# Two edge stages that walk the sorted edges in halves of 256 places by a list

**Profile.** How to read it: one execution, slowest core, us unless ns; L and a number is a source line. 1 busy time by engine, 2 the same in 40 slices (tenths; PEclk the granted TensorE clock), 3 DMA queues, 4 the chain that set the end, 5 groups by cost and what they waited for, 6 DMA issues and landing times. The chain is left out here.

```text
span 6999.3 us, 68755 instructions
## 1 busy us (share of the span) xinstructions
PE 4163.2 (59%) x17043; PEld 3009.6 (43%) x17043; DVE 3432.7 (49%) x8398; ACT 1922.4 (27%) x5018; POOL 3723.8 (53%) x3581
## 2 busy tenths in 40 slices
PE   0061466666666595477765844665459946786527
PEld 0031344444444474235554732443248834554415
DVE  6931577777777412536563035632441126553461
ACT  0000465556555121013442210000112212443201
POOL 0677677777776266017772735777014434776200
PEclk9985677777777698789885977777769977998659
DMA  1020344444444275133345413336026633334400
GB/s 40 3 69 3 109 131 130 130 132 136 129 129 108 78 214 150 72 139 102 103 103 56 123 49 99 104 105 94 17 76 189 189 110 86 101 101 82 41 22 18
DMA packets 390973, 677.40 MB, mean 97 GB/s; under 512 B 127989, under 2 KB 257180, under 8 KB 387124
## 3 DMA queue, kind: packets, MB, share of 16 engines
q0 software_dynamic: 188992, 431.92, 25.4%
q1 hardware_dynamic: 201638, 241.74, 10.6%
HBM read 591.29 MB, written 81.90 MB: 96 GB/s over the span
## 5 line engine op out<-in xcount | busy, mean ns | idle before, releaser
L1425 POOL DMA_INDIRECT g1e_got<-g_table,g1e_rc x496 | 487.1, 982 | 445.9 <-DMA g1e_rc<-rec_dst 295.0
L1666 POOL DMA_INDIRECT g0e_got<-g_table,g0e_rc x496 | 601.2, 1212 | 217.6 <-issue 140.2
L1425 POOL DMA_INDIRECT g3e_got<-g_table,g3e_rc x496 | 500.6, 1009 | 285.4 <-issue 142.8
L1668 POOL DMA_INDIRECT g0e_keyed<-g_keys,g0e_rc x496 | 540.2, 1089 | 156.5 <-issue 139.1
L1425 POOL DMA_INDIRECT g2e_got<-g_table,g2e_rc x496 | 478.0, 964 | 261.0 <-issue 144.2
L257 POOL DMA_INDIRECT rec_dst<-bydst_rc,bydst_sloti x391 | 394.0, 1008 | 294.5 <-DVEq L449 175.7
L1492 PE MATMUL g2e_pa<-g2e_got,g2e_placew 128*125 128x256 f32 x992 | 350.7, 516 | 311.6 <-issue 161.3
L1705 ACT ACTIVATE g0e_spaced<-g0e_spread 125x512 bf16<-125x512 f32 x992 | 499.1, 625 | 21.8 <-PE g0e_spread L1741 19.7
L2611 PE MATMUL f_p<-f_w2s,f_hid 128*128 128x256 f32 (+1 forms) x2176 | 493.1, 383 | 12.6 <-ACT f_hid L2631 1.7
L2600 PE MATMUL f_p<-f_xt,f_w1s 128*128 128x256 f32 (+1 forms) x2176 | 490.1, 382 | 12.8 <-DMA f_b2s<-in_L_ffn_b 7.2
L2631 ACT ACTIVATE f_hid<-f_p,f_b1s 128x256 f32<-128x256 f32 (+1 forms) x544 | 256.9, 472 | 805.5 <-PE f_p L2600 805.5
(11 more groups left out here) (652 smaller groups left out, 8137.0 us busy)
## 6 DMA issues: line engine op xcount, KB each, us to landing
f_w1s<-in_L_ffn_W SPq DMA_DIRECT2D x32, 1024.0 KB, 5.7
f_w2s<-in_L_ffn_W SPq DMA_DIRECT2D x32, 1024.0 KB, 7.6
g_table<-g1t_out SPq DMA_DIRECT2D x25, 1000.0 KB
f_w1s<-in_L_ffn_w SPq DMA_DIRECT2D x40, 512.0 KB
f_w2s<-in_L_ffn_w SPq DMA_DIRECT2D x40, 512.0 KB
f_results<-f_y SPq DMA_DIRECT2D x72, 256.0 KB, 2.2
f_b2s<-in_L_ffn_b SPq DMA_DIRECT2D x80, 128.0 KB, 6.9
f_rows<-XN SPq DMA_DIRECT2D x3, 3125.0 KB
```

Source lines behind the costliest of these rows:

```text
L1425: pool.indirect_dma_start(got[:, g % GOTS, j, :], None, table, bass.IndirectOffsetOnAxis(rc[:, g * GT + j, idx:idx + 1], 0))\
L1666: pool.indirect_dma_start(got[:, s, j, :], None, table, bass.IndirectOffsetOnAxis(rc[:, sl, j, R_IDX:R_IDX + 1], 0)).then_inc(got_in[s], 16)
L1668: pool.indirect_dma_start(keyed[:, s, j, :], None, keys, bass.IndirectOffsetOnAxis(rc[:, sl, j, R_KEY:R_KEY + 1], 0)).then_inc(got_in[s], 16)
```

**Timings so far.**

- median of three runs: 7004.78 us
- the profiled execution's own time: 7001.34 us
- its span: 6999.3 us
- granted TensorE clock, mean of the span: 0.798
- busy share PE / DVE / ACT / POOL: 59% / 49% / 27% / 53%
- busy from 3090 to 3743 us (relation stage): PE, DVE, ACT, POOL: 450.62, 380.37, 277.90, 487.11 us
- busy from 4240 to 4890 us (weighted-sum stage): the same: 364.18, 302.00, 12.98, 478.04 us
- busy from 5840 to 6550 us (attention stage): the same: 515.25, 315.44, 292.77, 500.61 us

**Reference program.**

```python
dst = minimum((3125 * uniform(50000) ** 2).astype(int32), 49999)   # low nodes have most edges
...
# layer 1, relation: mean over (relation, destination), then one weight per relation
seg = edge_type * N + dst
sums = segment_sum(x[src] * edge_weight[:, None], seg, R * N)
h = sums / maximum(segment_sum(ones, seg, R * N), 1.0)[:, None]
out = einsum('rnc,rco->no', h.reshape(R, N, C), weight) + x @ root + bias
...
# layer 2, weighted sum
agg = segment_sum(edge_vals[:, None] * x[edge_src], edge_dst, num_segments=N)
...
# layer 3, attention: weights from exp(leaky_relu(s_i + t_j)), summed by source over the edges and loops
```

**Patch.** For the relation and the weighted-sum stage the list is walked in halves of 256 places. The sort makes a list of the halves that hold edges (at least one for each tile): the tile of each and where it lies. The edge stage loads the records half by half by this list, 220 transfers in place of 4, and has 110 groups of two halves in place of 124 groups; each half has its own sum on TensorE and its own add on VectorE. In all three stages the one-hot has five buffers in place of four and is made four groups ahead in place of three, and TensorE multiplies a group's one-hot and rows before the spread of two groups later in place of after it.

```diff
+HALF = GE // 2
+HALVES = E // HALF + NT
+HALVES += -HALVES % 2
...
+class Halves:
+    def __init__(self, R):
+        self.rec, self.words, self.loc = R.rec_dst, REC, R_LOC
+        self.units, self.grain = HALVES * HALF // 128, HALF
+        self.tile_of, self.at = R.half_tile, R.half_at
...
 # sort_stage, VectorE, after the slots are made
+                if b.halves is not None:
+                    tiles_of, places = b.halves
+                    dve.memset(moved[:, 0, :], 0.0)
+                    dve.tensor_copy(moved[:, 1, :], gid[:, 0:HALVES])
+                    dve.drain()
+                    for tile in range(NT - 1):
+                        past = half[:, 1, tile:tile + 1]
+                        dve.tensor_scalar(moved[:, 2, :], gid[:, 0:HALVES], past, half[:, 2, tile:tile + 1],
+                                          ALU.is_ge, ALU.mult)
+                        dve.scalar_tensor_tensor(out=moved[:, 0, :], in0=gid[:, 0:HALVES], scalar=past, in1=moved[:, 0, :],
+                                                 op0=ALU.is_ge, op1=ALU.add)
+                        dve.drain()
+                        dve.tensor_tensor(moved[:, 1, :], moved[:, 1, :], moved[:, 2, :], ALU.add)
+                        dve.drain()
+                    dve.tensor_copy(tiles_of[:, :], moved[:, 0, :])
+                    dve.tensor_copy(places[:, :], moved[:, 1, :])
...
 # edge_stage
-    PART = -(-groups // PARTS)
-    turns, adds = (2, 4) if side is None else (1, 2)
+    halves = isinstance(b, Halves)
+    PART = RUN if halves else -(-groups // PARTS)
+    parts = -(-groups // PART)
+    turns, adds, ahead = 1, 2, 5
...
-            place = sb("place", [128, 4, GT, P], BF16)
+            place = sb("place", [128, ahead, GT, P], BF16)
...
 # SyncE
-            for c in range(PARTS):
+            if halves:
+                at_reg = sp.alloc_register(f"{name}_at")
+                for x in range(groups * sums):
+                    sp.reg_load(at_reg, b.at[0:1, x:x + 1])
+                    of = sp.snap(at_reg, min_val=0, max_val=NG * GE // HALF - 1)
+                    sp.dma_start(rc[:, x * each:(x + 1) * each, :], view[:, ds(of * each, each), :])\
+                        .then_inc(rec_in[x // sums // PART], 16)
+            for c in range(0 if halves else parts):
                 at = slice(c * PART * GT, min(b.units, (c + 1) * PART * GT))
                 sp.dma_start(rc[:, at, :], view[:, at, :]).then_inc(rec_in[c], 16)
             if side is not None:
                 side.sync(sp)
...
 # TensorE: this block (the sum of group n) now stands before the spread of group n + 2, not after it
+                g = n
+                if g >= 0:
+                    pe.wait_ge(weighed, g + 1)
+                    pe.wait_ge(*fetched(g))
+                    for j in range(GT):
...
 # VectorE
-            for n in range(-3, groups + 1):
+            for n in range(1 - ahead, groups + 1):
...
-                g = n + 3
+                g = n + ahead - 1
...
-                advance(own)
+                if n >= -3:
+                    advance(own)
...
-            relation_graph_layer(nc, R, a, by_dst)
+            relation_graph_layer(nc, R, a, Halves(R))
...
-            isomorphism_graph_layer(nc, R, a, by_dst)
+            isomorphism_graph_layer(nc, R, a, Halves(R))
```

More of the change, by code:

```diff
@@ L69, in __init__ @@
         self.tile_dst = sb("tile_dst", [128, NG], I32)
+        self.half_tile = sb("half_tile", [128, HALVES], I32)
+        self.half_at = sb("half_at", [128, HALVES], I32)
         self.tile_src = sb("tile_src", [128, NG], I32)
@@ L227, in __init__ @@
         self.sent = 0
+        self.halves = None
     def open(self, nc, ctx):
@@ L283, in sort_stage @@
         tot = sb("tot", [128, NT])
+        half = sb("half", [128, 3, NT])
+        halfi = sb("halfi", [128, NT], I32)
+        moved = sb("moved", [128, 3, HALVES])
         grp = sb("grp", [128, NT])
@@ L401, in _ @@
                 dve.drain()
+                if b.halves is not None:
+                    dve.tensor_scalar(halfi[:, :], tot[:, :], float(HALF - 1), None, ALU.add)
+                    dve.drain()
+                    dve.tensor_scalar(halfi[:, :], halfi[:, :], HALF.bit_length() - 1, None, ALU.arith_shift_right)
+                    dve.drain()
+                    dve.tensor_scalar(half[:, 0, :], halfi[:, :], 1.0, None, ALU.max)
+                    dve.drain()
+                    dve.tensor_tensor_scan(half[:, 1, :], one[:, :], half[:, 0, :], 0.0, ALU.mult, ALU.add)
+                    dve.scalar_tensor_tensor(out=half[:, 2, :], in0=grp[:, :], scalar=2.0, in1=half[:, 0, :],
+                                             op0=ALU.mult, op1=ALU.subtract)
                 dve.tensor_tensor_scan(endg[:, :], one[:, :], grp[:, :], 0.0, ALU.mult, ALU.add)
@@ L623 @@
 PARTS = 4
+RUN = 5
 def advance(program):
@@ L1367, in edge_stage, with part_in @@
     wide = table.shape[1]
-    PART = -(-groups // PARTS)
-    turns, adds = (2, 4) if side is None else (1, 2)
+    halves = isinstance(b, Halves)
+    PART = RUN if halves else -(-groups // PARTS)
+    parts = -(-groups // PART)
+    def part_in(c):
+        return rec_in[c], 16 * sums * len(range(c * PART, min(groups, (c + 1) * PART))) if halves else 16
+    turns, adds, ahead = 1, 2, 5
     with ExitStack() as ctx:
@@ L1395, in edge_stage @@
         pa = [ctx.enter_context(nc.psum_tensor(f"{name}_pa{k}", [P, 512], F32)) for k in range(adds)]
-        rec_in = [sem(f"rec_in{k}") for k in range(PARTS)]
+        rec_in = [sem(f"rec_in{k}") for k in range(parts)]
         got_in = [sem(f"got_in{k}") for k in range(GOTS)]
@@ L1407, in _ @@
         def _(sp):
-            view = b.rec[0:b.units * 128, :].rearrange("(p u) r -> p u r", p=128)
-            for c in range(PARTS):
+            view = b.rec[0:(NU if halves else b.units) * 128, :].rearrange("(p u) r -> p u r", p=128)
+            if halves:
[6 more added lines that the diff above has]
+            for c in range(0 if halves else parts):
                 at = slice(c * PART * GT, min(b.units, (c + 1) * PART * GT))
@@ L1413, in _ @@
                 side.sync(sp)
-            for c in range(PARTS):
-                sp.wait_ge(rec_in[c], 16)
+            for c in range(parts):
+                sp.wait_ge(*part_in(c))
         @block.gpsimd
@@ L1420, in _ @@
                 if g % PART == 0:
-                    pool.wait_ge(rec_in[g // PART], 16)
+                    pool.wait_ge(*part_in(g // PART))
                 if g >= GOTS:
@@ L1443, in _ @@
                     for j in range(GT):
-                        act.activation(placew[:, g % 3, j, :], place[:, g % 4, j, :], ACT.Copy, scale=weights[:, g % 4, j:j + 1])
+                        act.activation(placew[:, g % 3, j, :], place[:, g % ahead, j, :], ACT.Copy, scale=weights[:, g % 4, j:j + 1])
                     act.drain().then_inc(weighed, 1)
@@ L1466, in _ @@
                     for j in range(GT):
-                        last = pe.transpose(pt[g % turns][:, j * 128:(j + 1) * 128], place[:, g % 4, j, :], identb[:, :])
+                        last = pe.transpose(pt[g % turns][:, j * 128:(j + 1) * 128], place[:, g % ahead, j, :], identb[:, :])
                     last.then_inc(turned, 1)
+                g = n
[3 more added lines that the diff above has]
+                    for j in range(GT):
+                        x = (g * GT + j) // each
+                        if j % each == 0 and x >= adds:
+                            pe.wait_ge(added, x - adds + 1)
+                        last = pe.matmul(pa[x % adds][:, 0:width], placew[:, g % 3, j, :], got[:, g % GOTS, j, 0:width],
+                                         start=(j % each == 0), stop=(j % each == each - 1))
+                        if j % each == each - 1:
+                            last.then_inc(summed, 1)
                 g = n + 2
@@ L1483, in _ @@
                     last.then_inc(spreaded, 1)
[L1484 to L1495, removed]
                 advance(own)
@@ L1521, in ready @@
                 if g % PART == 0:
-                    dve.wait_ge(rec_in[g // PART], 16)
-            for n in range(-3, groups + 1):
+                    dve.wait_ge(*part_in(g // PART))
+            for n in range(1 - ahead, groups + 1):
                 g = n + 2
@@ L1563, in _ @@
                     ready(g)
-                    if g >= 4:
-                        dve.wait_ge(weighed, g - 3)
+                    if g >= ahead:
+                        dve.wait_ge(weighed, g - ahead + 1)
                     nodes = [128, GT, P]
-                    dve.tensor_tensor(place[:, g % 4, :, :], R.iota[:, 0:P].rearrange("p (a e) -> p a e", a=1).broadcast_to(nodes),
+                    dve.tensor_tensor(place[:, g % ahead, :, :], R.iota[:, 0:P].rearrange("p (a e) -> p a e", a=1).broadcast_to(nodes),
                                       rcf[:, at, b.loc:b.loc + 1].broadcast_to(nodes), ALU.is_equal)
@@ L3351, in program @@
```

(1 more changed line is left out.)

**Predicted.** The prediction took GpSimd's gathers to bound the three changed stages, with SyncE's record transfers delaying two. Relation +97, weighted sum +83 and attention -30 gave +150 us: 7150 us, range 7000 to 7240.

**After the run.** The edit cost 6.4% of the run time.

| | before | after |
|---|---|---|
| median | 7002.29 us (8 runs, 6993.37 to 7007.37) | 7451.1 us (8 runs, 7434.55 to 7455.08) |
| span of the profiled execution | 6999.3 us | 7457.1 us |
| busy share PE / DVE / ACT / POOL | 59 / 49 / 27 / 53% | 56 / 47 / 25 / 49% |
| granted TensorE clock, mean | 0.798 | 0.774 |
| gathers, relation stage: first to last start | 637 us for 496 | 896 us for 440 |

The ratio of the times is 1.0637 (95% interval 1.0625 to 1.0648): slower by 6.4%. Between the spans lie 457.8 us: +259 and +195 in the two stages with halves, -30 in the attention stage, and some 33 us outside these spans.

The account below looks back on a forecast made before the run.

Parts of the forecast that it names:

- That gathers set the pace, and that 56 fewer take 72 and 71 us off: Relation and weighted-sum stages: GpSimd's gathers set the pace; 440 instead of 496 take 72 and 71 us off the path.
- The stall on the mixer's loads: Both stages with halves: 220 record transfers on SyncE, 196 us, precede the mixer's loads; VectorE waits, GpSimd stops after about eight groups.
- the way to a faster kernel by the pace of the bare issue (0.38 us): SyncE's record transfers: at 0.38 us each, 84 us precede the mixer's loads; kernel about 6930 us; chance of faster 0.18.
- "102 groups of four gathers at 1.28 (524)", the pace after the stall: Relation stage after the mixer's loads: remaining 102 groups run at 1.28 us a gather, 524 us of the stage's 740.
- may fill its idle time: VectorE in the stages with halves: 220 adds instead of 124 may use up its idle time; no size given.
- The attention stage, 30 us less: Attention stage: sums ahead of the next spread and earlier one-hots take 30 us off GpSimd's 50.5 us of waits on TensorE.
- The longer list for the sort: Sort: its longer list should hide behind the scatter, with no time added.

**Why the prediction was right in its direction and wrong in its size.**

The forecast was 7150 us, slower by 150; measured were 7451 us, slower by 449.

**The main cause.** The change takes 56 gathers from each of two stages that GpSimd's gathers bound, and loses more in two places. First, 220 record transfers go out ahead of the mixer's weights; VectorE stands 172.0 us (relation) and 167.7 us (weighted sum) for the weights, and with it the whole edge loop. With the weights sent after the first five groups' records and nothing else different the kernel took 7115 us, 336 less. Second, each group now has two sums where it had one, with the same two sum banks; TensorE and VectorE work in turn instead of side by side, and GpSimd waits for them (this is what the forecast left out). With room for two groups of sums and nothing else different it took 7232 us, 219 less. With both it took 6900 us, ratio 0.987 to the kernel before.

**That gathers set the pace, and that 56 fewer take 72 and 71 us off: right where nothing else binds.** With early weights and one sum and add a group, leaving out the second ones (both halves go to the tile of the first), the two stages' gathers took 564 us (637 before) and 555 us (628 before), 73 us less each, and the kernel 6824 us.

**The stall on the mixer's loads: right.** The forecast took 0.89 us for a transfer with a register load, 196 us for 220; the trace shows 0.84 and 183 us, so the way to a faster kernel by the pace of the bare issue (0.38 us) fell. GpSimd stopped after 32 gathers, eight groups, as forecast. Taken together with the gathers saved, which it offset, the stall was forecast at 97 + 83 + 72 + 71 = 323 us, and its removal gave 336. The Trainium skill (DMA: Bandwidth & Descriptors, "Latency and other measured facts") gives about 600 ns as the floor of a `tensor_load`. The trace does not agree: its TENSOR_LOADs, these register loads, took 0.27 us on SyncE in the median and 0.30 us on VectorE.

**"102 groups of four gathers at 1.28 (524)", the pace after the stall: this step failed.** It took for granted that GpSimd would set the pace again. With early weights alone the gathers came every 1.67 us (relation) and 1.50 us (weighted sum), and GpSimd waited 187.2 and 128.2 us on TensorE. The forecast had said only that VectorE's 220 adds "may fill its idle time", and put no price on it. There was a price: an add costs VectorE 1.07 us with the idle time before it, and with early weights and room for the sums its turn took 6.3 us in the first part of the relation stage (3200 to 3440 us), where four gathers take 5.14. And a larger one was not seen: a count of two banks that means two groups with one sum a group means one group with two. This lock between TensorE and VectorE was worth 219 us, the second sum and add themselves 77 us with the lock gone: 296 us together, where the forecast fell 301 us short.

The new order on TensorE, a group's sum ahead of the spread of two groups later, is part of the lock in the relation stage, where VectorE waited 83.6 us for the spread from 3600 to 4046 us; what the old order alone would give back was not tried. It does not make the lock by itself. The weighted-sum stage has no spread, and there too the gathers came only every 1.50 us with early weights; and with early weights and one sum and add a group, in the new order, they came every 1.29 us in the relation stage.

**The attention stage, 30 us less: right in size.** The waits of GpSimd on TensorE fell from 50.5 to 11.0 us, and the gathers took 662 us, not 693; in four further kernels, with edits that do not act there, they took 658.5 to 661.4 us. Which of the two edits there did it, the earlier one-hot or the sum ahead of the spread, was not tried.

**The longer list for the sort: as forecast, hidden as far as can be seen.** The first graph stage's sums began at 777.7 us, where it was 776.6. Of the 33 us outside the gathers' spans, 11 lie ahead of the relation stage: its records began at 3110.3 us, where it was 3099.2. That is the variation of one execution against another, for with only the weights' order changed behind that point they began at 3097.6 us. Another 9 us lie at the ends of the relation stage (first gather 9.5 us behind the records' start, where it was 4.8; last add 30.2 us behind the last gather's start, where it was 25.6). The rest was not followed up.

**What to carry to other kernels.**

When a few large loads become many small ones on one queue, look at what stands behind them on that queue, and send first what others wait for. When a unit of work is cut in two, count again what each buffer holds: two slots that decoupled two engines may now hold a single step, and the engines then take turns. Price a small instruction by its period in the trace, with register load and drain, and not by its busy time, and compare a turn of every engine with the pace of the one that bounds.

**What the runs showed of the hardware that had not been expected.**

The engine that was made to wait also became slower. TensorE's granted clock over the relation stage was 0.72 in the changed kernel (0.83 before), and 0.65 over the weighted-sum stage (0.77 before), between its two levels of 1.2 and 2.4 GHz, where it sat idle between sums. With early weights alone, so without the long stall, it was still 0.78 and 0.68; with early weights and room for two groups of sums 0.85 and 0.76. A matmul of a sum took 631 ns in the median in both stages, where it was 379 and 496. With only early weights it stayed at 631 in both. With only room for two groups of sums it was 380 ns in the relation stage, even with the late weights, and still 631 in the weighted-sum stage; with both it was 380 and 562. The clock was not tested by itself, so its share of the 219 us is open.

In each of the two stages 220 transfers of 8 KB landed in 1.7 us each in the median (1.5 to 2.2) and did not slow the gathers. With early weights and one sum and add a group, where they ran beside the gathers, 147 gathers from 3110 to 3300 us took 946 ns in the median; before, 148 in the same stretch took 948 ns.
